# A twelve-layer decoder: layer 0's gate earlier, POOL's ternary weights moved, one rounding fused, one exponential split

## What was changed

On TensorE, layer 0's order becomes: ten dummy matmuls (eight before), the three projections, the context's centring, two dummies, the context's variance, two dummies, the gate, and then the output weights. The first tap of the inner convolution goes from VectorE to ScalarE. POOL does the ternary weights in six parts, one behind each of the first six rounds of parts of maxima in layer 3. The rounding of the scaled activations is one instruction of VectorE with two operations. In layer 10 ScalarE's exponential of each unit of 616 columns is two of 308, the first of which needs only the first half's subtraction.

```diff
--- before.py
+++ after.py
@@ -23,7 +23,7 @@
 ROUND = 1.5 * 2.0 ** 23
 
 WARM_STEP, WARM_STEPS = 1, 5
-WARM_START = 8
+WARM_START = 10
 NEG = -1e30
 PART = 4
 HALF = 2 * PART
@@ -378,16 +378,27 @@
                 nc.tensor.matmul(bank[4].rearrange("p (n c) -> p n c", n=4), zeros[:, 0:P], zeros[:, 0:P].unsqueeze(1).broadcast_to([P, 4, P]),
                                  start=True, stop=True)
 
+        def early_clock_pe(pe):
+
+            zeros = expd[1][:, 0:P].bitcast(BF16)
+            pe.wait_ge(sig("filled"), 6)
+            for _ in range(2):
+                nc.tensor.matmul(bank[4].rearrange("p (n c) -> p n c", n=4), zeros[:, 0:P], zeros[:, 0:P].unsqueeze(1).broadcast_to([P, 4, P]),
+                                 start=True, stop=True)
+
         def l0a_pe(pe):
             x_ready(pe, batch[0], 0)
             loaded(pe, "l0a_in")
-            for i, j in enumerate(L0A_ORDER):
-                if i == 2:
-                    ctx_norm_pe(pe)
+            for j in L0A_ORDER:
                 nc.tensor.matmul(bank[j], w("l0a_in", P * j, P * j + P), x_all, start=True, stop=True).then_inc(sig("l0a_projected"), 1)
+            ctx_norm_pe(pe)
+            early_clock_pe(pe)
+            ctx_norm_pe_var(pe)
+            early_clock_pe(pe)
+            l0a_gate_pe(pe)
 
         def l0a_out_pe(pe):
-            pe.wait_ge(sig("l0a_convolved"), 5)
+            pe.wait_ge(sig("l0a_convolved"), 6)
             for st in batch:
                 branch_pe(pe, st, [(centred_w("l0a_out"), a_inner[:, st.col:st.col + W])])
             for st in batch:
@@ -428,6 +439,11 @@
                 if i == 1:
                     ctx_norm_act(act)
 
+        def l0a_inner_act(act):
+            act.wait_ge(sig("l0a_convolved"), 5)
+            nc.scalar.activation(a_inner, a_kv[:, 3:3 + T], ACT.Identity, scale=vec("l0a_iw3"), bias=vec("l0a_ib"))\
+                .then_inc(sig("l0a_biased"), 1)
+
         def l0a_dve(dve):
             dve.wait_ge(sig("filled"), 4)
             for i, j in enumerate((1, 2)):
@@ -436,9 +452,10 @@
                     nc.vector.scalar_tensor_tensor(a_conv(j), a_proj(j)[:, k:k + T], vec("l0a_sw%d%d" % (j, k)), a_conv(j),
                                                    ALU.mult, ALU.add).then_inc(sig("l0a_convolved"), 1)
                     dve.wait_ge(sig("l0a_convolved"), 2 * i + 2 - k)
-            chain(dve, "dve", nc.vector.tensor_tensor(a_kv[:, 3:3 + T], a_conv(1), a_conv(2), ALU.mult))
-            chain(dve, "dve", nc.vector.tensor_scalar(a_inner, a_kv[:, 3:3 + T], vec("l0a_iw3"), vec("l0a_ib"), ALU.mult, ALU.add))
+            nc.vector.tensor_tensor(a_kv[:, 3:3 + T], a_conv(1), a_conv(2), ALU.mult).then_inc(sig("l0a_convolved"), 1)
             ctx_normed_dve(dve)
+            dve.wait_ge(sig("l0a_convolved"), 5)
+            dve.wait_ge(sig("l0a_biased"), 6)
             for k in (2, 1, 0):
                 chain(dve, "dve", nc.vector.scalar_tensor_tensor(a_inner, a_kv[:, k:k + T], vec("l0a_iw%d" % k), a_inner,
                                                                  ALU.mult, ALU.add))
@@ -725,7 +742,9 @@
                 self.apart = heads * (dv + 1) > 512
                 self.divisions = self.units if self.apart else tiles
                 self.result = wide_out if heads * dv > P else narrow_out
-                totals = {n: self.units for n in ("exp", "transposed", "probT", "weighted")}
+                self.exp_pieces = self.parts if len(self.streams) == 1 else 1
+                totals = {n: self.units for n in ("transposed", "probT", "weighted")}
+                totals["exp"] = self.units * self.exp_pieces
                 totals.update(scores=self.parts * self.units, less_max=self.parts * self.units, divided=self.divisions,
                               outT=len(self.streams), joined=len(self.streams), q_kept=q_blocks if q_blocks < 4 else 2, q_made=q_blocks)
                 self.base = dict(cross_totals)
@@ -792,7 +811,7 @@
                 if 0 <= u < a.units:
                     if len(a.streams) == 1:
                         keep_clock_up(pe, WARM_STEPS, spare_bank(a.layer))
-                    a.wait(pe, "exp", u + 1)
+                    a.wait(pe, "exp", a.exp_pieces * (u + 1))
                     if u >= 1:
                         a.wait(pe, "probT", u)
                     for j in range(a.chunks):
@@ -868,10 +887,13 @@
                     nc.scalar.activation(probT[u % 2][:, 0:P * a.chunks], a.turned(), ACT.Copy).then_inc(sig("cross_probT"), 1)
                 u = step
                 if u < a.units:
-                    a.wait(act, "less_max", a.parts * (u + 1))
                     if u >= 2:
                         a.wait(act, "transposed", u - 1)
-                    nc.scalar.activation(expd[u % 2][:, 0:M * a.unit], soft[u % 2][:, 0:M * a.unit], ACT.Exp).then_inc(sig("cross_exp"), 1)
+                    pieces = a.exp_pieces
+                    for k in range(pieces):
+                        a.wait(act, "less_max", a.parts * u + a.parts * (k + 1) // pieces)
+                        at = slice(M * a.unit * k // pieces, M * a.unit * (k + 1) // pieces)
+                        nc.scalar.activation(expd[u % 2][:, at], soft[u % 2][:, at], ACT.Exp).then_inc(sig("cross_exp"), 1)
                 if beside:
                     beside(act, step)
                 for s, st in a.ended(step, JOIN_LAG):
@@ -895,7 +917,7 @@
                         a.wait(dve, "scores", v + 1)
                         chain(dve, "dve", nc.vector.tensor_reduce(most, sc, X, ALU.max))
                         if u >= 2:
-                            a.wait(dve, "exp", u - 1)
+                            a.wait(dve, "exp", a.exp_pieces * (u - 1))
                         nc.vector.tensor_tensor(soft[u % 2][:, PART * M * k:PART * M * (k + 1)].rearrange("p (h m) -> p h m", h=PART), sc,
                                                 most.unsqueeze(2).broadcast_to([P, PART, M]), ALU.subtract).then_inc(sig("cross_less_max"), 1)
                 if beside:
@@ -1705,13 +1727,16 @@
                 norm_dve(dve, st, 3, centred_b("l1a_bo"), st.acc)
 
         def l1a_pool(pool):
-            l1f_weights_pool(pool)
+            pool.wait_ge(sig("l1f_scales"), 1)
             nc.gpsimd.memset(max_parts, 0.0).then_inc(sig("l1a_constants"), 1)
             pool.wait_ge(sig("l1a_constants"), L1A_CONSTANTS)
             nc.gpsimd.tensor_copy(shown.rearrange("p (t q) -> p t q", t=2), w("lowT").unsqueeze(1).broadcast_to([P, 2, P]))                .then_inc(sig("l1a_constants"), 1)
             for step in range(3, ROUNDS + LAG + 1):
                 if step % 3 == 0 and step <= ROUNDS:
                     l1a_max_parts_pool(pool, step // 3 - 1)
+
+                    if step // 3 - 1 < 6:
+                        l1f_weights_pool(pool, (step // 3 - 1) // 2, (step // 3 - 1) % 2)
 
         def l1a_max_parts_pool(pool, n):
             neg, rest = negmax2[n % 2][:, :, :], max_rest[n % 2][:, :, :]
@@ -1795,11 +1820,11 @@
             chain(dve, "dve", nc.vector.reciprocal(w_scale[:, :], w_scale[:, :]))
             nc.vector.reciprocal(w_back[:, :], w_scale[:, :]).then_inc(sig("l1f_scales"), 1)
 
-        def l1f_weights_pool(pool):
-            pool.wait_ge(sig("l1f_scales"), 1)
-            for m in range(3):
+        def l1f_weights_pool(pool, m, half):
+            if half == 0:
                 chain(pool, "pool", nc.gpsimd.tensor_scalar(w_whole[:, :], w(L1F_W[m]), w_scale[:, m:m + 1], ROUND, ALU.mult, ALU.add))
                 chain(pool, "pool", nc.gpsimd.tensor_scalar(w_whole[:, :], w_whole[:, :], ROUND, 1.0, ALU.subtract, ALU.min))
+            else:
                 nc.gpsimd.tensor_scalar(tern[m][:, :], w_whole[:, :], -1.0, None, ALU.max).then_inc(sig("l1f_tern"), 1)
                 pool.wait_ge(sig("l1f_tern"), m + 1)
 
@@ -1889,8 +1914,7 @@
             chain(dve, "dve", nc.vector.tensor_scalar(x_scale[:, :], x_scale[:, :], 127.0, None, ALU.mult))
             chain(dve, "dve", nc.vector.tensor_tensor(whole[1].rearrange("p (i d) -> p i d", i=NT), src,
                                                       x_scale[:, :].unsqueeze(2).broadcast_to([P, NT, P]), ALU.mult))
-            chain(dve, "dve", nc.vector.tensor_scalar(whole[1], whole[1], ROUND, None, ALU.add))
-            nc.vector.tensor_scalar(whole16[1], whole[1], ROUND, None, ALU.subtract).then_inc(sig("l1f_x_scaled"), 1)
+            nc.vector.tensor_scalar(whole16[1], whole[1], ROUND, ROUND, ALU.add, ALU.subtract).then_inc(sig("l1f_x_scaled"), 1)
             chain(dve, "dve", nc.vector.reciprocal(top[:, :], x_scale[:, :]))
             chain(dve, "dve", nc.vector.tensor_scalar(back_g[:, :], top[:, :], w_back[:, 0:1], None, ALU.mult))
             nc.vector.tensor_scalar(back_u[:, :], top[:, :], w_back[:, 1:2], None, ALU.mult).then_inc(sig("l1f_x_scaled"), 1)
@@ -2439,8 +2463,6 @@
             clock_up_pe(pe)
             l0a_pe(pe)
             out_pe(pe, 0)
-            ctx_norm_pe_var(pe)
```

(2 more changed lines are left out.)

## What the kernel has to compute

```python
# layer 0 (gated causal convolutions); z = x @ W_in + b_in, 3 blocks of 128 channels
q, k, v = split(dw_causal_conv(z, short_w, short_b))     # 3 taps
y = q * dw_causal_conv(k * v, inner_w, inner_b)          # 4 taps
x = layernorm(x + y @ W_out + b_out)
# layer 3: attention of 16 heads, in which no product is moved by the change; layer 5's weights are prepared beside it
# layer 5 (the L1 feed-forward; ternary weights, 8-bit activations)
scale = 1.0 / clip(mean(abs(w)), 1e-5);  wq = clip(round(w * scale), -1, 1) / scale
scale = 127.0 / clip(max(abs(x), -1), 1e-5);  xq = round(x * scale) / scale
y = bitlinear(silu(bitlinear(x, w_gate)) * bitlinear(x, w_up), w_down)
# layer 10: attention over 77 context tokens, 16 heads
attn = softmax(scores, axis=-1)
```

## Where the time went without the edit

| what | before |
|---|---|
| time, median of 3 | 314.79 us |
| the profiled execution's own time | 314.05 us |
| its span, slowest core (all cores) | 312.3 us (309.6 to 312.3) |
| TensorE (PE) busy | 282.3 us, 90% |
| VectorE (DVE) busy | 174.1 us, 56% |
| ScalarE (ACT) busy | 153.3 us, 49% |
| GpSimd (POOL) busy | 64.7 us, 21% |
| chain that ended last | PE 65%, DVE 15%, ACT 11%, issue 4%, DMA 3% |
| L1680, negated maxima of layer 3, DVE x32 | 25.4 us, 821 ns each |

### Its profile

How to read it: one execution, slowest core, us unless ns; L and a number is a source line. 1 busy time by engine, 2 the same in 40 slices (tenths; PEclk the granted TensorE clock), 3 DMA queues, 4 the chain that set the end, 5 groups by cost and what they waited for, 6 DMA issues and landing times.

```text
span 312.3 us, 4616 instructions; the slowest of 8 cores (309.6 to 312.3 us)
## 1 busy us (share of the span) xinstructions
PE 282.3 (90%) x1716; PEld 169.7 (54%) x1716; DVE 174.1 (56%) x370; ACT 153.3 (49%) x292; POOL 64.7 (21%) x112
## 2 busy tenths in 40 slices
PE   7797999999999889999988899988987899898987
PEld 2456987755556333343335489733453565455784
DVE  0555655267997577977842587248342217532552
ACT  1524654357544574655653365437742555423422
POOL 2600056942889602221300000000000000000000
PEclk9879999999999999999999999999999999999999
DMA  6998000000000014000000660000000000000000
GB/s 159 304 346 288 2 2 2 1 0 2 0 0 1 0 43 136 11 1 2 2 0 0 206 225 0 2 0 0 2 1 0 2 0 0 3 0 2 0 0 11
DMA packets 3222, 13.71 MB, mean 44 GB/s; under 512 B 768, under 2 KB 1280, under 8 KB 2816
## 3 DMA queue, kind: packets, MB, share of 16 engines
q1 hardware_dynamic: 3200, 13.42, 13.6%
HBM read 12.96 MB, written 0.46 MB: 43 GB/s over the span
## 4 chain that ended last, share of the span: by engine, by line
PE 65%; DVE 15%; ACT 11%; issue 4%; DMA 3%; SPq 1%; POOL 0%; DVEq 0%; ACTq 0%
PE psum L1041 9%; PE psum L850 5%; PE psum L218 4%; PE psum L786 4%; PE psum L1601 3%; DMA w_sb<-in_weights 3%; PE psum L230 3%; PE psum L799 3%; ACT squares L243 2%; PE psum L1548 2%; PE psum L2344 2%; PE psum L1564 2%; PE psum L1570 2%; PE psum L829 2%; PE psum L1553 2%
## 5 line engine op out<-in xcount | busy, mean ns | idle before, releaser
L218 PE MATMUL psum<-ident 128*128 128x512 bf16 x195 | 53.0, 380 | 0.5 <-DVE wide_out L1639 0.5
L1680 DVE TENSOR_REDUCE negmax<-psum 128x2 f32<-128x1024 f32 (+3 forms) x32 | 25.4, 821 | 6.9 <-PE psum L1553 6.7
L1041 PE MATMUL psum<-x_pad,w_sb 128*128 128x512 f32 x64 | 29.3, 595 | 0.0
L218 PEld LDWEIGHTS psum<-ident 128*128 128x128 bf16 x195 | 18.7, 99 | 16.9 <-issue 2.2
L896 DVE TENSOR_REDUCE smax<-psum 128x4 f32<-128x308 f32 x28 | 13.2, 473 | 14.3 <-PE psum L786 14.3
L850 PE MATMUL psum<-vals,probT 128*128 128x27 f32 (+7 forms) x148 | 20.4, 276 | 0.0
L786 PE MATMUL psum<-kheads,qT 128*128 128x308 f32 (+1 forms) x72 | 19.1, 384 | 0.4
L850 PEld LDWEIGHTS psum<-vals,probT 128*128 128x128 f32 (+1 forms) x148 | 18.4, 191 | 1.9 <-issue 1.8
L868 ACT ACTIVATE probT<-psum 128x640 f32<-128x640 f32 (+1 forms) x18 | 10.9, 608 | 14.5 <-PE psum L799 14.4
L874 ACT ACTIVATE expd<-soft 128x616 f32<-128x616 f32 (+1 forms) x18 | 10.8, 602 | 13.4 <-DVE soft L899 13.4
L1041 PEld LDWEIGHTS psum<-x_pad,w_sb 128*128 128x128 f32 x64 | 11.4, 190 | 10.5 <-issue 9.3
(11 more groups left out here) (397 smaller groups left out, 571.1 us busy)
## 6 DMA issues: line engine op xcount, KB each, us to landing
w_sb<-in_weights SPq DMA_DIRECT2D x1, 3264.0 KB, 13.2
w_sb<-in_weights SPq DMA_DIRECT2D x1, 2048.0 KB, 17.1
w_sb<-in_weights SPq DMA_DIRECT2D x1, 1104.0 KB, 20.1
w_sb<-in_weights SPq DMA_DIRECT2D x1, 896.0 KB, 9.6
w_sb<-in_weights SPq DMA_DIRECT2D x1, 832.0 KB, 21.7
w_sb<-in_weights SPq DMA_DIRECT2D x1, 720.0 KB, 22.8
w_sb<-in_weights SPq DMA_DIRECT2D x1, 704.0 KB, 11.0
ints_sb<-in_ints SPq DMA_DIRECT2D x1, 512.0 KB, 11.4
```

The lines of the kernel that those rows point to most:

```text
L218: nc.tensor.matmul(bank[b].rearrange("p (n c) -> p n c", n=4), ident16[:, :], ident16[:, :].unsqueeze(1).broadcast_to([P, 4, P]), start=Tr ...
L1041: nc.tensor.matmul(bank[n], w("l0f_w1", 512 * e + P * blk, 512 * e + P * blk + P), x_all, start=True, stop=True)\
L1680: ins = nc.vector.tensor_reduce(negmax2[n % 2][:, i, :], round_banks("max", step)[:, :, at:at + l1a_len(i)], X, ALU.max, negate=True)
```

## Measured

New time over old: 0.9947, so faster.

The changed kernel takes 313.75 us (median of 22 executions, 311.16 to 314.92), the kernel before in the same comparison 314.6 us (313.34 to 316.3). The ratio is 0.9947, 95% interval 0.9927 to 0.9967: 1.7 us faster, where 3.6 us were forecast (314.8 to 311.2). The two medians are only 0.85 us apart, because the changed kernel's executions fall into two groups, 6 from 311.16 to 311.54 us and 12 from 313.69 to 314.92; the means, 314.69 and 313.21, are 1.5 us apart. Executions of over 330 us, in which two or more cores had a mean granted clock of 0.91 or less, are left out of every ratio here.

A forecast was written before the change was run, and what follows sets the result against it. The prediction gave each of four places its own limit, with VectorE setting layer 0's end. Its sum was 314.8 - 3.6 (layer 0) - 0.3 (layer 10) + 0.3 (ternary weights) = 311.2 us, range 309.6 to 313.2.

The forecast's parts named there:

- The term for layer 0: Layer 0: gate at full clock about 2.5 us instead of 4.98, product starting near 16.4 instead of 20.03; 3.6 us gained.
- up to 1 us more: Layer 0's projections: two longer warm-up matmuls may bring the full clock forward, gaining up to 1 us; none counted.
- the early dummy matmuls leave hardly a pause: Layer 0, TensorE: hardly a pause before the gate, so six taps at full clock take about 2.5 us.
- VectorE sets the end: Layer 0: the gate ends near 14.4, so VectorE's taps, about 14.0 to 16.4, decide when the product starts.
- Layer 10's exponential in two halves: Layer 10: the last exponential on the chain falls from 0.72 to about 0.4 us; 0.3 us gained.
- The fused rounding: Quantised layer: VectorE saves 0.43 us, but the chain's 3.02 us of dummy matmuls end as VectorE does; nothing gained.
- Ternary weights made by POOL beside attention: Attention: POOL's 14 to 16 us of work moved there; an estimated 0.3 us lost to shared access.
- The strong rival: Attention: POOL slows VectorE's maxima by a fifth, up to 5 us on the chain, ending near 315.9 us; slower by over 0.2%: 0.07.

The follow-up runs named there:

- the last comparison: The unchanged changed kernel, run beside one with five more dummies ahead of the wait for the second transfer: 332.55 and 334.62 us; kernel before 316.33 us.

## Review

### Why the prediction was wrong

The main cause: the gain was read off one core, and that core had half the clock in the gate; five of the eight didn't. The prediction took layer 0's gate (six matmul passes) from 4.98 us to about 2.5 and counted 3.6 us for layer 0. On the core of which it spoke that was about right: from the first weights to the centring, TensorE's first matmul of layer 0's output, it took 20.83 - 5.67 = 15.16 us before; after the change it took 17.89 - 6.81 = 11.08 us on the same core and 18.71 - 6.92 = 11.79 on the slowest, so 4.1 and 3.4 us less. But on the five other cores the gate took 2.78 us before the change already, it ended before VectorE's own taps, and VectorE set the end: the centring began at 17.98 to 18.79 us on these, and at 16.72 to 18.71 on the seven cores that had a short gate after the change, 0.9 us earlier in the mean. And taking the slow gates away could not by itself bring 3.6 us to the end: in the profiled execution of the kernel before, a core with a short gate ended at 312.1 us, 0.2 us ahead of the last. The mean time of an execution fell from 314.69 to 313.21 us, by 1.5; the ratio of 0.9947, 1.7 us, says nearly the same.

The term for layer 0 is too large by what the clock did on that one core. The granted clock of 0.56 in the gate already says what the full clock would give: 4.98 x 0.56 = 2.8 us, measured 2.77 to 2.84.

Four things lie between that core and the end of the program.

- On a core whose clock is full throughout, the order is worth little. From the first weights to the centring the one core of the kernel before with full pace in projections and gate took 11.26 us, and such cores after the change take 10.83 to 11.08. Where the projections were slow and the gate short it was 12.14 to 12.24 us before and 11.79 after. So the new order and the tap on ScalarE give about 0.4 us, and projections at full pace about 0.9 us more: it is the second that the prediction named ("up to 1 us more") and set at nothing.
- The first weights don't come to all cores at once. In the two profiled executions they were there between 5.4 and 7.0 us. Before, the last core at the centring was one with early weights and a slow gate; after, it is one with late weights (6.92) and slow projections (4.28 us, against 2.81 on the seven others). The 3.4 us from the weights on became 2.1 us on the program's clock (20.83 to 18.71). The sum took both ends from one core's timeline and had no term for this.
- The half clock isn't gone, and it costs more where it falls now. The step "the early dummy matmuls leave hardly a pause" failed, and with it "VectorE sets the end" on such cores. With layer 0's change alone, two cores with weights by 4.9 us ended their projections at 7.8, waited until 9.6 for the second transfer of weights, fell to a granted clock of 0.50 and took 5.49 us for the gate. The gate ended at 17.7, 2.2 us earlier than on the slow core before (19.92), but the centring began at 20.4 and 20.6, hardly earlier than its 20.83: the centring of the output weights and the context's keys now stand behind the gate, and from the gate's end to the residual's centring it is 2.7 us instead of 0.9. With five more dummies ahead of that wait, a core with weights at 5.1 us kept the full clock and took 2.84. This was shown on one core; the times of that kernel were useless for another reason, the third level of the clock in the last section.
- Some core loses its clock later too. A stretch from 160 to 172 us costs 2.8 us (before, core 0: centring at 17.98, end at 312.1, where 17.98 + 291.35 = 309.3 was due), and one from 284 to 292 us costs 0.8 to 1.1 us; there are others from 20 to 28 us. The first two were in the kernel before as well. In 11 of 22 executions of the changed kernel the last core is at 312.0 us or over, in the others from 309.4 to 311.9. How these 11 divide among the wait in layer 0 and the later stretches is not settled: the stretch from 160 us came on 4 of 64 profiled cores, and with seven dummies there on none of 16, which is no proof at that rate, and the ratio of the change with them (0.9932, 0.9901 to 0.9962) can't be told from that of the plain change (0.9947, 0.9927 to 0.9967).

The six new dummies carry the gain in time. With the new order and the tap on ScalarE but without them the kernel takes 1.0000 of the time before (0.9973 to 1.0028): the mean core ended 0.8 us earlier, 0.3 us of it from outside layer 0, and the last core did not. In its profile six cores had projections of 4.33 to 5.46 us instead of 2.81 and one had a slow gate. The dummies without the order were not tried, nor the two at the start apart from the four behind.

The clock's point of change differs by core and execution for the same program: a gate of 2.78 us on five cores and of 4.54 to 5.00 on three. The Trainium skill, page "TensorE: Matmul & The Clock Gate", section "What's actually happening", calls the window by which the clock is gated "free-running" and says that it doesn't start anew with the kernel. By that rule one core's trace is one draw, and the all-core traces here agree.

The other steps, one by one.

- Layer 10's exponential in two halves: forecast 0.3 us, measured 14.98 to 14.71 us for the layer, 0.27. Right in size and mechanism; the last piece takes 0.46 us where about 0.4 was written.
- The fused rounding: forecast nothing, since the dummies on the chain were said to end as VectorE does. Measured 0.22 us (layer 5 from 22.28 to 22.06). VectorE ended at 208.74 (208.31 + 0.43) and the next transposes began at 208.79, 3.69 us behind the layer's first ones (205.10). With one instruction less it ends at 206.30 (205.87 + 0.43), and they begin at 206.61, 3.49 us behind (203.12). So in the kernel before the dummies ended about 0.2 us ahead of VectorE, and VectorE was what TensorE waited for: their end of 208.75 in the chain is modelled. The rest of the 0.43 us is hidden behind the dummies, as was said.
- Ternary weights made by POOL beside attention: forecast a loss of 0.3 us, measured 0.17 us (layer 3 from 69.08 to 69.25). Right in kind, a little smaller. The strong rival, maxima slowed by a fifth, didn't come: 820 ns each against 821. Taking them out of POOL's earlier stretch gained nothing either: layers 1 and 2 took 76.46 and 76.44 us.
- These three parts alone, with layer 0 as before, gave a ratio of 0.9994 (0.9970 to 1.0018), so 0.3 us is a sum of layer lengths in traces and not of timings.

### What to carry to other kernels

Before a granted clock of 0.5 goes into a sum, look at the same stretch on every core: a cost that three of eight cores have is not taken off the other five, and the end is set by whichever core is last after the change. Where a sum begins at a transfer, take each core's own arrival, and see what a core that gets its data early will wait for next; its clock may fall in that wait, and it may come in last. When work is moved behind a slow step, add it to what follows that step: here a slow gate came to cost 1.8 us more. Dummy matmuls and a new order are two changes: here the order alone was worth nothing in time. And count the executions that a ratio leaves out: in the last comparison the changed kernel's median over all its executions was 332.55 us, against 316.33 for the kernel before.

### What was not expected of the hardware

- A third level of the clock. In 6 of 8 executions of the changed kernel on one chip, and in all 13 of the two kernels with more dummies in layer 0, two to six cores had a mean clock of 0.89 to 0.91, and the program took 332 to 337 us. In the profiled ones that is a granted clock of 0.81 from about 10 us until about 170 us. A gate took 3.44 us there instead of 2.77. Counted over all comparisons, executions of over 330 us were 4 of 116 of the kernels with eight dummies at the start and none about the context (the kernel before 3 of 80), and 25 of 63 of those with ten or more. The share differs by occasion: in the first comparison it was none of 22 for both, later 4 of 13 for layer 0's change alone beside 1 of 30 for the kernel before, and 6 of 8 beside 2 of 11. So the dummies at the start go with it; which of them, and how the chip comes in, was not tried. The Trainium skill, page "TensorE: Matmul & The Clock Gate", section "Seeing it yourself", names such a level, 13/16, as a limit on peak current that takes a whole die once three of its cores run dense matmuls. The level agrees, 13/16 being 0.81; the extent doesn't: with the five dummies cores 0, 1, 4 and 5 had it and cores 2, 3, 6 and 7 did not, two of either die.
- The record of the clock at the start. On the core with projections of 5.46 us the granted clock reads 1.00 in every window up to 16 us, though the same matmuls take 2.81 us elsewhere. So a slow start is read from the length of the first matmuls as well as from the clock.
- VectorE beside POOL. One addition over 128x308, with layer 0's change alone on core 1, took 2.13 us from 12.02, while POOL's two memsets ran from 12.08 to 13.94; on core 2, after the memsets, it took 0.38. That the memsets held it up is argued from the times alone. It cost nothing there, since the slow gate ended later.
